# Two stages of one kernel put into one block of programs, with the hand-over work moved across the boundary

**Trace summary.** The page is one execution under the profiler, slowest core; times in us unless marked ns, Lnnn a source line. Parts: engine busy times, 40 slices in busy tenths (PEclk is TensorE's granted clock), DMA queues, the critical chain, the costliest instruction groups (busy, mean ns, idle before and its releaser), DMA issues.

```text
span 1131.7 us, 20358 instructions
## 1 busy us (share of the span) xinstructions
PE 1009.9 (89%) x7783; PEld 558.8 (49%) x7783; DVE 714.9 (63%) x1267; ACT 440.2 (39%) x761; POOL 537.2 (47%) x432
## 2 busy tenths in 40 slices
PE   4989898888731779999999999999999999999996
PEld 2433333333210336466565664665756646657554
DVE  6767677787871447565676575655765756557542
ACT  1777775676644213133141231331412313214121
POOL 2667674476774615345145253451552534515500
PEclk9999999999965879999999999999999999999998
DMA  8978778565311001110101011001011110010100
GB/s 244 281 251 293 231 218 257 155 201 163 123 61 40 28 20 29 38 28 22 33 19 37 28 28 37 28 19 37 19 37 28 28 37 28 19 37 19 28 10 19
DMA packets 70580, 92.12 MB, mean 81 GB/s; under 512 B 39312, under 2 KB 40080, under 8 KB 70544
## 3 DMA queue, kind: packets, MB, share of 16 engines
q1 hardware_dynamic: 70544, 91.66, 27.3%
HBM read 49.43 MB, written 8.39 MB: 51 GB/s over the span
## 4 chain that ended last, share of the span: by engine, by line
PE 56%; issue 4%; DVE 3%; POOL 2%; ACT 1%; DMA 1%; SPq 1%; POOLq 0%; DVEq 0%
PE ffn_sum L1155 7%; PE ffn_sum L1156 7%; PE proj L1218 5%; PE proj L1219 5%; PE proj L1220 5%; PE proj L1113 3%; PE proj L1114 3%; PE proj L1115 3%; PE transposed L1107 3%; DVE ctx_lo L1013 2%; PE ffn_sum L1114 2%; PE ffn_sum L1115 2%; PE ffn_sum L1113 2%; PE ffn_sum L1204 2%; PE transposed L1191 1%
## 5 line engine op out<-in xcount | busy, mean ns | idle before, releaser
L844 POOL TENSOR_TENSOR roped<-rope_cos,rope_sin 128x512 f32<-128x512 f32 x80 | 101.5, 1269 | 250.9 <-DVE rope_sin L982 250.9
L430 DVE TENSOR_REDUCE row_max<-score_rows 128x1 f32<-128x512 f32 x256 | 163.0, 677 | 47.5 <-PE score_rows L585 47.3
L1155 PE MATMUL ffn_sum<-x_hi,ffn_w 128*128 128x128 f16 x1408 | 167.1, 221 | 7.7 <-DMA x_lo<-x_lo_rows 7.7
L384 ACT ACTIVATE exps<-score_cols 128x512 f32<-128x512 f32 x256 | 139.3, 600 | 76.5 <-PE score_cols L600 75.3
L1156 PE MATMUL ffn_sum<-x_lo,ffn_w 128*128 128x128 f16 x1408 | 166.9, 221 | 0.0
L1155 PEld LDWEIGHTS ffn_sum<-x_hi,ffn_w 128*128 128x128 f16 x1408 | 138.1, 98 | 12.9 <-DMA x_lo<-x_lo_rows 8.2
L585 PE MATMUL score_rows<-k_parts,q_parts 96*128 96x512 f32 x256 | 121.3, 489 | 25.7 <-DMA k_parts<-qk_split 13.9
L1156 PEld LDWEIGHTS ffn_sum<-x_lo,ffn_w 128*128 128x128 f16 x1408 | 138.6, 98 | 2.3
L600 PE MATMUL score_cols<-q_parts,k_parts 98*128 98x512 f32 x256 | 108.7, 433 | 19.1 <-ACT exps L384 11.0
L327 POOL TENSOR_TENSOR exp_sums<-exps 128x512 f32<-128x512 f32 x64 | 84.0, 1344 | 53.6 <-PE score_rows L585 35.1
L585 PEld LDWEIGHTS score_rows<-k_parts,q_parts 96*128 96x128 f32 x256 | 52.1, 205 | 114.5 <-DVE row_max L430 64.0
(11 more groups left out here) (133 smaller groups left out, 1973.7 us busy)
## 6 DMA issues: line engine op xcount, KB each, us to landing
q_parts<-qk_split SPq DMA_DIRECT2D x45, 256.0 KB, 4.0
k_parts<-qk_split SPq DMA_DIRECT2D x45, 256.0 KB, 4.5
attn_slots<-in_w_attn SPq DMA_DIRECT2D x20, 512.0 KB, 6.6
ffn_w<-in_w_ffn SPq DMA_DIRECT2D x13, 704.0 KB, 8.0
qk_split<-in_qk SPq DMA_DIRECT2D x15, 512.0 KB, 5.8
raw_ffn<-in_w_ffn SPq DMA_DIRECT2D x8, 704.0 KB, 5.9
v_t<-in_v_t SPq DMA_DIRECT2D x16, 256.0 KB, 5.2
h_rows<-tok_out_sum SPq DMA_DIRECT2D x16, 256.0 KB, 4.9
```

The costliest lines, as they stand in the source:

```text
L384: nc.scalar.activation(E[:, n % NE, :], ST[n % 3][:, :], ACT.Exp, scale=TOK_SCALE).then_inc(exp_done, 1)
L430: nc.vector.reduce_max(row_max[:, g % 2, k:k + 1], S[n % NS][:, :], AX.X).then_inc(s_free, 1)
L844: nc.gpsimd.tensor_tensor(rope[:, c, :], ra[c % 2][:, :], rb[c % 2][:, :], ALU.add).then_inc(added, 1)
L1155: nc.tensor.matmul(dst, w, x2h[:, k, :], start=(k == 0), stop=False)
```

**Timings so far.**

- time, median of 3 (lowest to highest): 1133.35 us (1128.32 to 1135.99)
- the profiled execution, its own time and its span: 1133.45 us, span 1131.7 us
- busy over the span: PE, DVE, ACT, POOL: 1009.9, 714.9, 440.2, 537.2 us
- PE busy in 300:310, 310:320, 320:330: 5.90, 3.67, 6.76 us
- PE busy in 330:340, 340:350, 350:360, 360:400: 0.00, 5.35, 0.00, 22.45 us
- granted PE clock in the same stretches: 1.00, 0.66, 0.83; 0.52, 0.63, 0.54, 0.76
- PE busy in 450:500, granted clock: 49.81 us, 1.00

**Reference program.**

```python
weight = softmax(einsum('bct,bcs->bts', q * scale, k * scale))
h = einsum('bts,bcs->bct', weight, v)                    # 64 x 32 x 512: 2048 rows of 512

h = h + attn(layernorm(h))       # 16 heads, 4 kv heads, head dim 128, causal over 32 rows:
                                 # Wq, Wk, Wv, rms norm, rotary embedding, softmax, Wo
h = h + ffn(layernorm(h))        # sigmoid(x @ Q(w1).T) * (x @ Q(w2).T) @ Q(w3).T

def Q(w):                        # ternary weights
    return clip(round(w / (mean(abs(w)) + 1e-8)), -1, 1)
```

**Modification.** Both stages now stand in one block, so that an engine goes from its stage-1 program to its stage-2 program without a boundary. The tiles of the first row tile (`Rows`) lie where buffers of earlier groups lay. Its rows are loaded during group 14 and normalized, split and turned during groups 14 and 15. Of the attention chunks, 14 instead of 17 are split within the groups, two (14 and 15) behind the last group and four (16 to 19) in stage 2's first tile; the last two ternary chunks (10 and 11) are made in the first tile too. PE waits for the chunks where it reads them.

```diff
+    def attn_high(self, nc, act, c):
+        act.wait_ge(self.chain, SCALED)
+        if c > 0:
+            act.wait_ge(self.a_lo, c)
+        scale = self.scale[:, self.part_of(c):self.part_of(c) + 1]
+        nc.scalar.activation(self.hi(c * A_CHUNK, A_CHUNK), self.raw(c), ACT.Copy, scale=scale).then_inc(self.a_hi, 1)
+        nc.scalar.activation(self.raw(c), self.raw(c), ACT.Copy, scale=scale).then_inc(self.a_scaled, 1)
+
+    def attn_low(self, nc, pool, c):
+        pool.wait_ge(self.a_hi, c + 1)
+        pool.wait_ge(self.a_scaled, c + 1)
+        nc.gpsimd.tensor_tensor(self.lo(c * A_CHUNK, A_CHUNK), self.raw(c), self.hi(c * A_CHUNK, A_CHUNK), ALU.subtract
+                                ).then_inc(self.a_lo, 1)
...
-        A_CONVERTED = shares([0] * 9 + [1, 2, 2, 2, 3, 3, 4, 3])
-        IN_RAW, IN_SPLIT = (0, 1, 2, 3, 4, 5, 7, 10), (6, 9, 11)
-        F_CONVERTED = shares([0] * 8 + [1] * 6 + [3, 3])
+        A_CONVERTED = shares([0] * 9 + [1, 2, 2, 2, 3, 2, 2])
+        F_CONVERTED = shares([0] * 8 + [1] * 6 + [3, 1])
...
+                if g == NG - 2:
+                    sp.wait_ge(st_done, STEPS * (NG - 2))
+                    sp.wait_ge(h_out, DMA)
+                    rows1.load(sp, 0, h1[0:P, :])
+                    rows1.load_constants(sp, tables_in, norm_in, mask_in)
...
-                for c in {NG - 2: (7, 9, 10), NG - 1: (11,)}.get(g, ()):
+                for c in {NG - 2: (7, 9), NG - 1: (10,)}.get(g, ()):
                     convert_ffn(c)
+            rows1.turn(sp, 0)
+            convert_ffn(11)
             store_h(NG - 1)
...
                 for b in range(GB):
                     sum_pair(g, b)
+                if g == NG - 1:
+                    rows1.low(nc, pool, 0)
...
+                    W.attn_low(nc, pool, c)
                 if g + 3 < NG:
                     lower(g + 3)
                 for c in A_CONVERTED[g][2:]:
-                    attn_low(c)
-            for c in A_CONVERTED[NG]:
-                attn_low(c)
+                    W.attn_low(nc, pool, c)
+                if g == NG - 2:
+                    pool.wait_ge(rows1.const_set, 1)
+                    rows1.inv_std(nc, pool, 0, 0)
+            for c in WO_LATE[:2]:
+                W.attn_low(nc, pool, c)
...
+                    if (g, u) == (NG - 1, 5):
+                        rows1.high(nc, act, 0)
+            for c in WO_LATE[:2]:
+                W.attn_high(nc, act, c)
...
             take_transposed(NG - 1)
+            dve.wait_ge(st_done, STEPS * (NG - 2))
+            rows1.set_constants(nc, dve)
+            rows1.stats_of(nc, dve, 0, 0, rows1.h_ln)
             unscales()
-            for c in F_CONVERTED[NG - 2]:
-                below(c)
-                above(c)
+            c, *others = F_CONVERTED[NG - 2]
+            W.below(nc, dve, c)
+            W.above(nc, dve, c)
+            rows1.scale_tables(nc, dve)
+            rows1.apply(nc, dve, 0, 0, rows1.h_ln, rows1.xn)
+            for c in others:
+                W.below(nc, dve, c)
+                W.above(nc, dve, c)
             turn_sums(NG - 2)
             finish_group(NG - 2)
             for c in F_CONVERTED[NG - 1]:
-                below(c)
-                above(c)
+                W.below(nc, dve, c)
+                W.above(nc, dve, c)
...
+    def turn(self, sp, n):
+        sp.wait_ge(self.x_hi, n + 1)
+        sp.dma_start(self.tiles.xh[:, :, :], self.tiles.xhr[:, :], transpose=True).then_inc(self.x_turned, DMA)
+        sp.wait_ge(self.x_lo, n + 1)
+        sp.dma_start(self.tiles.xl[:, :, :], self.tiles.xlr[:, :], transpose=True).then_inc(self.x_turned, DMA)
...
+    def high(self, nc, act, n):
+        act.wait_ge(self.done[0], n + 1)
+        nc.scalar.copy(self.tiles.xhr[:, :], self.xn[:, :]).then_inc(self.x_hi, 1)
+
+    def low(self, nc, pool, n):
+        pool.wait_ge(self.x_hi, n + 1)
+        nc.gpsimd.tensor_tensor(self.tiles.xlr[:, :], self.xn[:, :], self.tiles.xhr[:, :], ALU.subtract
+                                ).then_inc(self.x_lo, 1)
...
-            turn_x(0)
...
-            pool.wait_ge(const_set, 1)
-            inv_std(0, 0, ln1_var, ln1_rstd)
-            x_low(0)
             rope_sum(0, 0)
 
             def body(n, attn, ffn):
@@ -865,19 +950,20 @@
                 for c in range(1, 1 + KV):
                     rope_sum(n, c)
                 if not (isinstance(n, int) and n + 1 >= NTT):
-                    inv_std(n + 1, 0, ln1_var, ln1_rstd)
-                    x_low(n + 1)
+                    rows1.inv_std(nc, pool, n + 1, 0)
+                    rows1.low(nc, pool, n + 1)
+                    if isinstance(n, int) and n == 0:
+                        for c in WO_LATE[2:5]:
+                            W.attn_low(nc, pool, c)
                     rope_sum(n + 1, 0)
-                inv_std(n, 1, ln2_var, ln2_rstd)
+                if isinstance(n, int) and n == 0:
+                    W.attn_low(nc, pool, WO_LATE[5])
+                rows1.inv_std(nc, pool, n, 1)
...
-            take_x(0)
             square(0, 0)
...
+                if first:
+                    W.attn_high(nc, act, WO_LATE[2])
...
+                        if first and (f, m) == (1, 1):
+                            W.attn_high(nc, act, WO_LATE[3])
...
+                if first:
+                    W.attn_high(nc, act, WO_LATE[4])
...
+                if first:
+                    W.attn_high(nc, act, WO_LATE[5])
...
+                if first:
+                    W.below(nc, dve, TERNARY_LATE[0])
+                    W.above(nc, dve, TERNARY_LATE[0])
...
+                if first:
+                    W.below(nc, dve, TERNARY_LATE[1])
...
+                if first:
+                    W.above(nc, dve, TERNARY_LATE[1])
...
+                if first and c == 0:
+                    pe.wait_ge(W.a_lo, V_CHUNKS)
+                if first and c == 4:
+                    pe.wait_ge(*banks_read)
...
+                    if first:
+                        pe.wait_ge(W.a_lo, at // A_CHUNK + 1)
...
+                if isinstance(n, int) and n == 0:
+                    pe.wait_ge(W.f_done, F_CHUNKS)
...
+        with ExitStack() as over:
+            tokens = TokenTiles(sb_in(over))
+        rest = BlockTiles(sb_in(ctx))
+        W.other_raw = {c: tokens.qk[:, :, :].rearrange("p s t -> p (s t)")[:, 0:F_CHUNK] for c in IN_SPLIT}
+        W.other_raw[IN_OTHER[0]] = W.ffn[:, :].bitcast(FP32)[:, 5 * F_CHUNK:6 * F_CHUNK]
+        W.other_raw[IN_OTHER[1]] = rest.late_raw
+        rows1 = Rows(rest, sem)
+        block = ctx.enter_context(nc.Block())
+        banks_read = token_attention(nc, block, sem, tokens, W, rows1, qk, vt, h1, tables, norm_w, mask, ident, w_attn,
+                                     w_ffn)
+        blocks(nc, block, sem, rest, W, rows1, banks_read, h1, out)
```

More of the change, by code:

```diff
@@ L39, with __init__ @@
 X_SCALE = 2.0 ** 11
+SCALED = 4
+IN_RAW, IN_SPLIT, IN_OTHER = (0, 1, 2, 3, 4, 5, 7, 10), (6, 9), (8, 11)
+WO_LATE = range(14, 20)
+TERNARY_LATE = (10, 11)
 class Weights:
-    def __init__(self, sb):
+    def __init__(self, sb, sem):
         self.attn = sb("attn_slots", [P, (A_CHUNKS + 1) * A_CHUNK])
         self.ffn = sb("ffn_w", [P, FFN_W], F16)
+        self.raw_ffn = sb("raw_ffn", [P, F_CHUNK])
+        self.ident = sb("ident", [P, P])
         self.scale = sb("w_scale", [P, 4])
+        self.thr, self.nthr = sb("w_thr", [P, 3]), sb("w_nthr", [P, 3])
         self.eps_q, self.eps_k = sb("eps_q", [P, 1]), sb("eps_k", [P, 1])
@@ L50, in __init__, with part_of, ffn_raw, ffn_raw_in @@
         self.halves = self.attn[:, :].bitcast(F16)
+        self.chain, self.thr_set = sem("w_chain"), sem("w_thr_set")
+        self.a_hi, self.a_scaled, self.a_lo = sem("w_a_hi"), sem("w_a_scaled"), sem("w_a_lo")
+        self.f_below, self.f_done = sem("w_f_below"), sem("w_f_done")
+        self.f_in = [sem(f"w_f_in{n}") for n in range(3)]
+        self.other_raw = {}
+    def part_of(self, c):
+        return [lo <= c * A_CHUNK < hi for lo, hi in ATTN_PARTS].index(True)
+    def ffn_raw(self, c):
+        return self.other_raw.get(c, self.raw_ffn[:, :])
+    def ffn_raw_in(self, c):
+        if c in IN_SPLIT:
+            return self.f_in[1], DMA * (IN_SPLIT.index(c) + 1)
+        if c in IN_OTHER:
+            return self.f_in[2], DMA * (IN_OTHER.index(c) + 1)
+        return self.f_in[0], DMA * (IN_RAW.index(c) + 1)
+    def attn_high(self, nc, act, c):
[10 more added lines that the diff above has]
+                                ).then_inc(self.a_lo, 1)
+    def below(self, nc, dve, c):
+        dve.wait_ge(*self.ffn_raw_in(c))
+        dve.wait_ge(self.thr_set, 2 if c < 2 * KD else 4)
+        nc.vector.tensor_scalar(self.ternary(c), self.ffn_raw(c), self.nthr[:, c // KD:c // KD + 1], None, ALU.is_lt
+                                ).then_inc(self.f_below, 1)
+    def above(self, nc, dve, c):
+        dve.wait_ge(self.f_below, c + 1)
```

(180 more changed lines are left out.)

131 lines of the change are left out of this document (17 added, 114 removed).

**After the run.** New time over old: 0.9756, so faster.

The changed kernel took 1105.18 us (median of five, 1103.43 to 1115.52) against 1133.35 us: ratio 0.9756, interval 0.9728 to 0.9785. The profiled execution took 1115.52 us with a span of 1113.7 us. It is the longest of the five: its stage 1 ran at a lower granted clock and stored the rows of the 13th group, up to which stage 1 has the same work in both kernels, 12.98 us later than in the trace of before (287.82 against 274.84), and those of the 14th 12.95 us later.

What follows compares the result with a forecast made beforehand. PE was taken to bound stage 2 after its first tile, with a GpSimd-paced chain of hand-overs before it. The sum was 1133 - 35 (earlier rotary sums) + 4 (given back), about 1102 us, range 1092 to 1111.

Steps and rivals of the forecast that it cites:

- GpSimd sets the hand-over: Between last group and first tile: GpSimd's pairs near 316, sums end near 332, rotary sums at 343, 35 us earlier.
- A hand-over costs 4.5 us: Behind the last group, each chunk passing between ScalarE and GpSimd takes 2.12 us work and 2.42 waiting, about 4.5.
- ScalarE's wait of 12.63 us in group 15: Before the change, ScalarE stands 12.63 us: a chunk's high part waits for GpSimd's low part, computed behind the group's sums.
- 4 us given back in the first tile: Stage 2's first tile: 4 us lost to GpSimd and VectorE hindering each other and to a later softmax.
- The way to a slower kernel: First tile lengthened in full by hand-overs and ternary work, colder PE clock adds some ten: 1146 us; chance of slower 0.03.

Runs made afterwards that it cites:

- second profiled execution: The changed kernel run again with nothing edited, for a second trace because the first one's stage 1 ran late: 1103.72 us, ratio 0.9753 to the kernel before.

**Why the prediction was right.**

The main cause of the measured outcome: the chain that GpSimd works off between the last group's sums and the first tile's rotary sums got shorter, so that these start 35.3 us earlier (47.02 instead of 82.29 us behind the store of the 14th group's rows, a common mark near the end of stage 1). What follows took only 1.2 and 4.3 us longer in the two profiled executions of the changed kernel. The chain in the trace of before and in the second of these two, in us:

| stretch of GpSimd's time line | before | changed | saved |
|---|---|---|---|
| from the 14th store to the last group's sums | 24.48 | 20.85 | 3.63 |
| these sums, changed: with the first row tile's low part | 15.91 | 14.98 | 0.93 |
| low parts of chunks behind the sums, six and then three | 24.83 | 11.19 | 13.64 |
| from there to the first rotary sum | 17.07 | 0 | 17.07 |

The first low part behind the sums, on which the second and third rows rest, before and then changed:

```profile
336.12 2.11 POOL L338 TENSOR_TENSOR attn_slots<-attn_slots 128x1024 f16<-128x1024 f32 x1
```

```profile
333.85 2.13 POOL L90 TENSOR_TENSOR attn_slots<-attn_slots 128x1024 f16<-128x1024 f32 x1
```

Three parts of the change were undone one at a time. With all six late chunks (14 to 19) handed over behind the last group, and so four more in front of the tile, the rotary sums came 18.17 us later and the kernel took 1123.60 us. With the first rows made late they came 10.44 us later, 1115.60 us. With the boundary put back they came 6.96 and 6.92 us later, in two runs of 1118.97 and 1119.40 us. Together that is about 35.5 us, so near the boundary the three parts account for the gain. The medians don't add up in this way: the kernel with the boundary took 14 to 16 us longer than the changed one, twice what its traces show near the boundary. In these two traces the rest lies ahead of the 14th store, in stage 1, and why is open.

- **GpSimd sets the hand-over.** Forecast: the last group's first sums (of pairs) at 316, all its sums done near 332, rotary sums at 343. In the second profiled execution, less the 2.29 us by which its stage 1 ran later than in the trace of before: pairs at 316.58, sums done at 331.59, rotary sums at 342.75. Every time came out within a microsecond. The one in the middle did so partly by luck: the forecast took over the durations of before, 9.03 and 6.94 us, which reach 331.97 without the row tile's low part. That measured 1.80 us, and the sums 6.99 and 6.29, so that they made room for it. Beside them VectorE started three ternary passes instead of five; that this is why they were shorter was not tested.
- **A hand-over costs 4.5 us.** Four of them measured 18.17 us, 4.54 each.
- **ScalarE's wait of 12.63 us in group 15.** The prediction began its account of the chain with it. It was a sign of GpSimd's queue. With the chunks split between groups and end as before, the wait was 13.07 us; with all six late chunks behind the last group it was 8.77 us; the rotary sums started at the same place, 65.45 and 65.19 us behind the store. The forecast sum was not built on the wait, so it did no harm; whoever had booked those microseconds would have counted them twice.
- **4 us given back in the first tile.** Measured 2.5 and 3.2 (35.45 and 36.09 us from the first rotary sum to Wo's first product instead of 32.94). It is not due to the attention chunks: without any of them in the tile it was as long (35.26 and 35.68). That leaves the ternary chunks; a tile without them was not run, but the trace of the changed kernel shows the place. GpSimd, then VectorE, in the second profiled execution:

```profile
358.75 1.91 POOL L936 TENSOR_TENSOR roped<-rope_cos,rope_sin 128x512 f32<-128x512 f32 x1
360.62 2.40 POOL L939 TENSOR_TENSOR rms_inv<-mean_sq,minus_half 128x4 f32<-128x4 f32 x1
```

```profile
357.71 1.83 DVE L96 TENSOR_SCALAR ffn_w<-raw_ffn,w_nthr 128x1408 f16<-128x1408 f32 x1
359.57 2.57 DVE L101 SCALAR_TENSOR_TENSOR ffn_w<-raw_ffn,w_thr,ffn_w 128x1408 f16<-128x1408 f32 x1
```

  and the same GpSimd operations of the kernel before:

```profile
391.74 1.26 POOL L844 TENSOR_TENSOR roped<-rope_cos,rope_sin 128x512 f32<-128x512 f32 x1
392.96 1.02 POOL L847 TENSOR_TENSOR rms_inv<-mean_sq,minus_half 128x4 f32<-128x4 f32 x1
```

  Beside the two ternary passes the sum takes 1.91 instead of 1.26 us, and the power of 128x4 elements 2.40 instead of 1.02: 2.03 of the 2.51 us. The other 0.5 lie between the tile's last rotary operation on GpSimd and Wo's first product; that the softmax there is what came later, as forecast, is not shown. The Trainium skill, "SBUF — State Buffer", section "SBUF: two separate sides", says that the port pair which VectorE and GpSimd share is an exclusive lock and not a split of bandwidth: a GpSimd instruction takes it, and so does a VectorE instruction in a two-port mode or one with two inputs in SBUF beside a GpSimd instruction that reads SBUF, for the whole instruction, and the other waits. The trace agrees with that: an operation on four elements per partition was held by 1.38 us, and it ended 0.88 us behind the second pass (363.02 against 362.14), about the time that it takes alone. The first pass has one input in SBUF; whether it ran in a two-port mode no trace shows. VectorE's passes were held too. Earlier in the same trace, while GpSimd stood still (313.74 to 315.65), a first pass took 0.95 us, and a second one, started ahead of GpSimd's next operation, 1.69, instead of the 1.83 and 2.57 above:

```profile
314.24 0.95 DVE L96 TENSOR_SCALAR ffn_w<-raw_ffn,w_nthr 128x1408 f16<-128x1408 f32 x1
315.23 1.69 DVE L101 SCALAR_TENSOR_TENSOR ffn_w<-raw_ffn,w_thr,ffn_w 128x1408 f16<-128x1408 f32 x1
```

- **The way to a slower kernel**, in which six hand-overs of 4.5 us and ten of ternary passes lengthen the first tile: the tile grew by 2.5 and 3.2 us, not by 37, whatever PE's clock did in it included (the terms of that way, 1133 - 35 + 37 + 10, give 1145; 1146 was stated). Only four of the hand-overs stood in it, and they ran in idle time.
- **1102 against 1105.18 us.** The terms near the boundary give 1133.35 - 35.3 + 2.5, which is 1100.6. Where the other 4.6 us of the median lie is not shown, because the median execution has no trace. The likely place is stage 1, whose pace the prediction took as fixed: the two traces of the changed kernel reached the 14th store 12.95 and 2.29 us later than the trace of before. Why that differs is open.

**What to carry to other kernels.**

Between two stages, find the engine whose queue leads from the last work of one to the first work of the next, and count what stands in it; a wait on another engine, even a long one, may be only that queue seen from outside. Work that the next stage reads late can go into its first tile, if the engines idle there (four chunks fewer in the queue: 18.2 us), and the first inputs should be made ahead of the queue's last items (10.4 us). A boundary that takes half a microsecond costs more than that, here 6.9 us near the boundary, when it forbids the first product to run under the last hand-overs.

**What the runs showed of the hardware.**

The same program ran stage 1 at two paces. In the first trace of the changed kernel the granted PE clock, a share of full speed, was 0.86 on the mean between 150 and 200 us; in its second trace, between the same times, it was 0.97:

```profile
150.00:200.00 50.00, 42.40 (x218) 17.17 (x217) 37.37 (x72) 32.67 (x56) 26.98 (x19) 0.97 0.77 217
```

In the first of them the store of the 14th group's rows came 10.66 us later (308.68 against 298.02). The seven traces of the changed kernel and of its variants, in which stage 1 has the same work up to the 13th group, go the same way: four had 0.86 in that stretch and this store at 306.21 to 308.77, one 0.90 and 302.34, two 0.97 and 296.30 and 298.02. That the clock is what makes the late ones late is not shown. Single traces of one kernel therefore can't be compared by their spans here, but distances from a common event close to the stretch in question agreed within 0.1 us (from that store to the first rotary sum 47.05 and 47.02 us with the change, 53.98 and 53.94 with the boundary put back).

VectorE and GpSimd hold each other up instruction by instruction: beside two ternary passes of VectorE a power of 128x4 elements on GpSimd took 2.40 us instead of 1.02, and the passes 1.83 and 2.57 us instead of 0.95 and 1.69.
